# A graph network in one kernel: rings of four and half-block gathers in layer one, and a scatter that waits only for the one eight back

**Profile.** The page is one execution under the profiler, slowest core; times in us unless marked ns, Lnnn a source line. Parts: engine busy times, 40 slices in busy tenths (PEclk is TensorE's granted clock), DMA queues, the critical chain, the costliest instruction groups (busy, mean ns, idle before and its releaser), DMA issues.

```text
span 8973.4 us, 263401 instructions
## 1 busy us (share of the span) xinstructions
PE 6186.7 (69%) x110667; PEld 5573.5 (62%) x110667; DVE 6386.6 (71%) x7053; ACT 3163.2 (35%) x4113; POOL 4261.4 (47%) x4075
## 2 busy tenths in 40 slices
PE   5666556555555555556665667776888885999998
PEld 4556555444444444445544446666888885999997
DVE  7878656655555555545544447886999998999996
ACT  2333222255555555501110111112999894000000
POOL 4445666656555565566666661000444443222221
PEclk8878777687888877857666668987999997999998
DMA  7785111255555655523333333333888885666663
GB/s 129 124 133 95 23 23 24 56 143 141 141 136 143 147 137 139 138 55 94 89 86 82 87 79 105 117 114 107 278 278 279 275 281 168 197 200 199 199 197 104
DMA packets 1224726, 1243.72 MB, mean 139 GB/s; under 512 B 661235, under 2 KB 1017395, under 8 KB 1223733
## 3 DMA queue, kind: packets, MB, share of 16 engines
q1 hardware_dynamic: 846161, 753.26, 30.9%
q10 hardware_dynamic: 274786, 427.06, 17.9%
q0 software_dynamic: 103168, 54.68, 2.7%
HBM read 834.10 MB, written 400.43 MB: 138 GB/s over the span
## 4 chain that ended last, share of the span: by engine, by line
PE 20%; DVE 19%; ACT 17%; issue 17%; another core or an unknown queue 11%; DMA 9%; ACTq 5%; DVEq 3%; SPq 0%; POOL 0%; POOLq 0%
ACT msg_more L1376 6%; ACT agg L1438 6%; PE banks L1607 5%; DMA target_marks<-agg 4%; DMA lo_bc<-source_marks 4%; ACT msg L1390 3%; DVE hot_d L1002 3%; PE banks L1517 3%; DVE msg L1167 3%; PE banks L1636 2%; PE banks L1511 2%; ACTq L1360 2%; DVE msg L1173 2%; ACTq L1379 2%
## 5 line engine op out<-in xcount | busy, mean ns | idle before, releaser
L720 POOL DMA_INDIRECT slot_table<-recs,idx_now x3224 | 3234.3, 1003 | 2001.2 <-issue 1036.1
L732 POOL TENSOR_TENSOR msg<-msg 128x448 f32<-128x448 f32 x728 | 966.4, 1327 | 2460.0 <-DVE msg L1105 1438.6
L1607 PE MATMUL banks<-hot_d,msg 128*96 128x256 bf16 x11466 | 1757.1, 307 | 72.8 <-issue 50.6
L1607 PEld LDWEIGHTS banks<-hot_d,msg 128*96 128x96 bf16 x11466 | 1450.2, 140 | 147.7 <-issue 92.5
L1002 DVE TENSOR_TENSOR hot_d<-lodl,banks 128x2560 bf16<-128x2560 bf16 (+2 forms) x702 | 1123.2, 1600 | 343.9 <-remote 316.8
L1438 ACT CAST agg<-agg 128x3584 fp8e4<-128x3584 bf16 x364 | 1146.6, 3178 | 158.0 <-DMA target_marks<-agg 115.3
L1636 PE MATMUL banks<-parts,lo_bc 128*128 128x32 bf16 x15288 | 546.9, 182 | 685.7 <-issue 406.6
L1615 PE MATMUL banks<-parts,hot_t 128*128 128x96 bf16 x5096 | 390.9, 238 | 875.6 <-ACT msg L1390 667.2
L1636 PEld LDWEIGHTS banks<-parts,lo_bc 128*128 128x128 fp8e4 x15288 | 478.2, 100 | 814.1 <-issue 688.2
L1615 PEld LDWEIGHTS banks<-parts,hot_t 128*128 128x128 bf16 x5096 | 302.8, 115 | 1034.8 <-issue 983.9
L1657 PE MATMUL banks<-x_win,agg 128*128 128x32 bf16 x30576 | 824.9, 177 | 58.7 <-DVE agg L1021 53.0
(11 more groups left out here) (201 smaller groups left out, 9630.5 us busy)
## 6 DMA issues: line engine op xcount, KB each, us to landing
dl_bc<-row_table SPq DMA_DIRECT2D x364, 448.0 KB, 5.2
target_marks<-agg SPq DMA_DIRECT2D x364, 448.0 KB, 3.5
dl_bc<-target_marks SPq DMA_DIRECT2D x364, 448.0 KB, 4.2
lo_bc<-row_table ACTq DMA_DIRECT2D x468, 320.0 KB
slot_table<-zeros SPq DMA_DIRECT2D x52, 1617.0 KB, 12.1
rec_in<-slot_table ACTq DMA_DIRECT2D x364, 231.0 KB
lo_bc<-source_marks ACTq DMA_DIRECT2D x364, 224.0 KB
near<-source_marks SPq DMA_DIRECT2D x364, 224.0 KB
```

The lines of the kernel that those rows point to most:

```text
L720: pool.indirect_dma_start(out=slot_dram[c.number], out_offset=bass.IndirectOffsetOnAxis(ap=idx_now[:, c.slot, g:g + 1], axis=0), in_=recs[ ...
L732: pool.tensor_tensor(msg3[:, n % ring, :, at + D:at + 2 * D], msg3[:, n % ring, :, at:at + D], top3[:, n % ring, :, at:at + D], ALU.subtra ...
L1607: mm = t.matmul(banks[0:3 * D, 6 + blk.par, 0:WIN], rows[:, g, :], hot[:, g // 2, :, g % 2], start=(blk.b == 0 and g == 0), stop=(blk.b == ...
```

**Starting point.**

- time, median of 3 runs: 8942.8 us (8938.78 to 8945.83)
- the profiled execution's own time: 8975.17 us
- its span: 8973.4 us
- PE busy: 6186.7 us (69%)
- DVE busy: 6386.6 us (71%)
- ACT busy: 3163.2 us (35%)
- POOL busy: 4261.4 us (47%)
- scatters, POOL busy: 3234.3 us in 3224, the last at 5442.3 us
- mean granted TensorE clock: 0.823 of full speed

**Task.**

```python
edge_index = jnp.stack([src, dst])
x = _layernorm(x + segment_sum(x[src], dst))                          # layer one
x = _layernorm(x + L1_gnn(x, edge_attr_32, eps, W1, b1, W2, b2))      # layer two
x = _layernorm(x + segment_sum(x[cols] * vals[:, None], rows) @ w)    # layer three
x = _layernorm(x + L3_gnn(x, edge_index, w_src, w_tgt, gate_bias))    # layer four
# inside layer two:
msg = jax.nn.relu(x[src] + edge_attr)
agg = jax.ops.segment_sum(msg, dst, num_segments=n_nodes)
```

**Modification.** In layer one, `hot_t`, `hot_d` and `msg` get four buffers each, laid into tiles that layer one didn't use in full. The gathers of a block go to halves of five groups over a ring of five banks, and each half waits for the copy of the half that had its bank. PE waits for both copies of a block right before it sums it, no longer before the gather two blocks ahead. DVE makes `hot_t` four blocks and `hot_d` two blocks ahead, and the sums of a finished chunk are added at the fourth block of the next, no longer at the second. Each scatter waits for the one eight before it, also across chunks; the signal that a quarter of a chunk's records is spent comes seven scatters later.

```diff
@@ -38,6 +38,7 @@
 WHOLE = (P - 1) // 16 * 16
 RING = 4
 FOUND = 5
+HALF = SBG // 2
 LEAD = 3
 
 
@@ -64,6 +65,7 @@
         self.b = place % self.per_chunk
         self.slot = place % 2
         self.third = self.number % 3
+        self.fourth = place % RING
         self.h0 = self.n * self.b
         self.n = min(self.n, HB - self.h0)
         self.hs = slice(self.h0, self.h0 + self.n)
@@ -203,6 +205,20 @@
         near_now = msg_more[:, 0, :].bitcast(BF16)[:, 0:SBG * P].rearrange("p (s m) -> p s m", s=2)
         near1 = lo_bc[:, 0:HB * P // 2]
         more = lo_bc[:, HB * P // 2:HB * P]
+        spare_words = rec_in[:, :, :, :].rearrange("p b g q -> p (b g q)").bitcast(BF16)
+        hot_d_flat = hot_d[:, :, :, :, :].rearrange("p r a n t -> p (r a n t)")
+        hot_t_flat = hot_t[:, :, :].rearrange("p s m -> p (s m)")
+        msg_flat = msg[:, :, :, :].rearrange("p s g q -> p (s g q)")
+        msg_more_flat = msg_more[:, :, :].rearrange("p s q -> p (s q)").bitcast(BF16)
+        wide_d, wide_t, wide_m = SBG * WIN, SBG * P, SBG * 3 * D
+        piece = lambda flat, first, n: flat[:, first:first + n]
+        windows_of = lambda flat: flat.rearrange("p (a n t) -> p a n t", n=WIN, t=2)
+        hot_d0 = [windows_of(piece(flat, k * wide_d, wide_d)) for flat in (hot_d_flat, spare_words) for k in (0, 1)]
+        hot_t0 = [piece(hot_t_flat, 0, wide_t), piece(hot_t_flat, wide_t, wide_t),
+                  piece(msg_more_flat, wide_t, wide_t), piece(msg_more_flat, 2 * wide_t, wide_t)]
+        msg0 = [flat.rearrange("p (g q) -> p g q", g=SBG) for flat in (
+            piece(msg_flat, 0, wide_m), piece(msg_flat, wide_m, wide_m), piece(hot_t_flat, 2 * wide_t, wide_m),
+            piece(msg_more_flat, 3 * wide_t, wide_m))]
         in_groups = lambda words: words.rearrange("p (g q) -> p g q", g=BG)
         halved = lambda words: words.bitcast(BF16).rearrange("p (g q t) -> p g q t", g=BG, t=2)[:, :, :, 1]
         msg_words = [msg[:, :, :, :].rearrange("p s g q -> p (s g q)").bitcast(F32),
@@ -697,10 +713,6 @@
             pool.affine_select(out=earlier[:, :, :], in_=earlier[:, :, :], compare_op=ALU.is_gt, fill=0.0,
                                base=0, pattern=[[1, G], [0, P]], channel_multiplier=-1).then_inc(numbered, 1)
 
-            def wait_run(c, g):
-                for lane in range(LANES):
-                    pool.wait_ge(scattered[lane], landed(lane, c.number, len(range(lane, g, LANES))))
-
             def scatter_chunk(c, loads):
                 pool.wait_ge(ranked, c.number + 1)
                 pool.wait_ge(recs_in[c.slot], 16 * (len(SPANS) + 1) * c.turn + 16 * loads)
@@ -713,14 +725,13 @@
                 pool.wait_ge(staged, 2 * c.number + 2)
                 for g in range(G):
                     lane = g % LANES
-                    if g and lane == 0:
-                        wait_run(c, g)
-                    if g in (16, 32, 48):
+                    if g >= LANES or c.number:
+                        pool.wait_ge(scattered[lane], landed(lane, c.number, len(range(lane, g, LANES))))
+                    if g - (LANES - 1) in (16, 32, 48):
                         pool.sem_inc(spent, 1)
                     pool.indirect_dma_start(
                         out=slot_dram[c.number], out_offset=bass.IndirectOffsetOnAxis(ap=idx_now[:, c.slot, g:g + 1], axis=0),
                         in_=recs[:, c.slot, g, :], in_offset=None).then_inc(scattered[lane], 16)
-                wait_run(c, G)
 
             for number in range(NCH):
                 scatter_chunk(Chunk(number // 2, number % 2), 4 if number == NCH - 1 else len(SPANS) + 1)
@@ -1009,7 +1020,7 @@
                 dve.wait_ge(gathered[q], blk.number + 1)
                 dve.wait_ge(near_kept, blk.number + 1)
                 by_two = lambda tile: tile.rearrange("p (a t) -> p a t", t=2)
-                v.tensor_tensor(by_two(hot_t[:, blk.slot, 0:blk.n * P]), by_two(lo_bc[:, blk.across]),
+                v.tensor_tensor(by_two(hot_t0[blk.fourth][:, 0:blk.n * P]), by_two(lo_bc[:, blk.across]),
                                 far_p.to_broadcast([P, blk.n * P // 2, 2]), ALU.is_equal).then_inc(hot_t_made[q], 1)
 
             def make_hot_td(blk):
@@ -1041,15 +1052,18 @@
                 v.tensor_copy(banks[:, 5, WIN:WIN + 1], part_two[:, :].bitcast(F32))
                 dve.drain()
                 first = SourceBlock(0, 0)
-                make_hot_t(0, first)
-                make_hot_t(0, first.ahead(1))
+                for k in range(RING):
+                    make_hot_t(0, first.ahead(k))
+                for k in (0, 1):
+                    make_hot_d(0, first.ahead(k), hot_d0[k])
                 for blk, more in source_sweep(dve):
+                    if more >= RING:
+                        make_hot_t(0, blk.ahead(RING))
                     if more >= 2:
-                        make_hot_t(0, blk.ahead(2))
-                    make_hot_d(0, blk, hot_d[:, blk.slot])
-                    if blk.b == 1:
+                        make_hot_d(0, blk.ahead(2), hot_d0[blk.ahead(2).fourth])
+                    if blk.b == 3:
                         add_sums(0, agg, blk.chunk, 1 - blk.par, blk.number + 1)
-                add_sums(0, agg, NCH, 1, SBLOCKS + 2)
+                add_sums(0, agg, NCH, 1, SBLOCKS + 4)
                 dve.drain().then_inc(added[0], 1)
 
             def sum_edges():
@@ -1289,7 +1303,8 @@
                 act.sem_inc(w_out[slot], 16)
                 act.sem_inc(far_out[slot], 16)
                 act.sem_inc(near_out[slot], 16)
-            act.sem_inc(near_kept, 2)
+            act.sem_inc(near_kept, RING)
+            act.sem_inc(taken[0], 1)
             act.sem_inc(far_kept, 4)
 
             def copy_prefixes(c):
@@ -1373,9 +1388,9 @@
 
                     act.wait_ge(hot_t_made[0], blk.number + 1)
                     wait_alone(act, near_out[blk.slot], 16 * (SBPC * blk.turn + blk.place // 2) + 16)
-                    s.copy(near_now[:, blk.slot, 0:blk.n * P // 2].bitcast(F8), hot_t[:, blk.slot, 0:blk.n * P],
+                    s.copy(near_now[:, blk.slot, 0:blk.n * P // 2].bitcast(F8), hot_t0[blk.fourth][:, 0:blk.n * P],
                            saturate=False).then_inc(near_kept, 1)
-                    act.wait_ge(near_kept, blk.number + 3)
+                    act.wait_ge(near_kept, blk.number + RING + 1)
                     act.dma_start(near_dram[bass.ds(blk.chunk, 1), :, halves(blk)].rearrange("c p s -> (c p) s"),
                                   near_now[:, blk.slot, 0:blk.n * P // 2]).then_inc(near_out[blk.slot], 16)
 
@@ -1384,11 +1399,12 @@
                     load_lo(first.ahead(k))
                 keep_near(first)
                 for blk, more in source_sweep(act):
-                    act.wait_ge(gathered[0], blk.number + 3)
+                    act.wait_ge(gathered[0], blk.number + RING + 1)
                     act.wait_ge(summed[0], blk.number + 1)
-                    for j, n in ((0, 5), (1, blk.n - 5)):
-                        s.copy(msg[:, blk.slot, 5 * j:5 * j + n, :].rearrange("p g f -> p (g f)"),
-                               banks[:, 2 * blk.slot + j, 0:3 * D * n]).then_inc(taken[0], 1)
+                    for j, n in ((0, HALF), (1, blk.n - HALF)):
+                        s.copy(msg0[blk.fourth][:, HALF * j:HALF * j + n, :],
+                               banks[:, (2 * blk.place + j) % FOUND, 0:3 * D * n].rearrange("p (g f) -> p g f", g=n)
+                               ).then_inc(taken[0], 1)
                     if more >= 1:
                         keep_near(blk.ahead(1))
                     if more >= SBPC:
@@ -1480,7 +1496,8 @@
         def _(pe):
             t = nc.tensor
             pe.sem_inc(moved_done, 1)
-            for q in range(4):
+            pe.sem_inc(gathered[0], RING)
+            for q in (1, 2, 3):
                 pe.sem_inc(gathered[q], 2)
             pe.wait_ge(numbered, 9)
             pe.wait_ge(lows_made, 1)
@@ -1591,7 +1608,7 @@
             def start_sums(q):
 
                 t.matmul(banks[0:3 * D, 7, 0:WIN], null[0:1, 0:3 * D], null[0:1, 0:WIN], start=True, stop=True
-                         ).then_inc(summed[q], 2)
+                         ).then_inc(summed[q], RING if q == 0 else 2)
 
             def slots_of(blk, g):
                 return slice(g * P, (g + 1) * P)
@@ -1609,22 +1626,25 @@
                 mm.then_inc(summed[q], 1)
 
             def sum_sources():
-                def gather(blk):
+                def gather(blk, taken_before):
                     pe.wait_ge(hot_t_made[0], blk.number + 1)
                     for g in range(blk.n):
-                        mm = t.matmul(banks[:, 2 * blk.slot + g // 5, 3 * D * (g % 5):3 * D * (g % 5 + 1)],
-                                      hot_t[:, blk.slot, slots_of(blk, g)],
+                        if taken_before is not None and g % HALF == 0:
+                            pe.wait_ge(taken[0], taken_before + g // HALF)
```

(13 more changed lines are left out.)

**Predicted.** Layer one was taken as bound by its order, with no engine full, and layer two as slowed by scatters. Gains of 400 and 180 us, about 580 together, gave 8360 us, range 8170 to 8600.

**Outcome.** The kernel now needs 25.9% more time.

The changed kernel takes 11260.89 us (median of 8 runs, 11252.29 to 11269.68) against 8943.84 us for the kernel before beside it. The ratio is 1.2588, 95% interval 1.2574 to 1.2603: 26% slower, where 8360 us was forecast.

A forecast was written before the change was run, and what follows sets the result against it.

The forecast's parts named there:

- The step that failed: Scatters beside all stages: 950.4 us in 316 pauses could go, the new waits being mostly free.
- off the path: The scatters' earlier end by itself gains nothing, since layer two never catches up with them.
- The arithmetic of the scatters' pace: Scatters, 1.67 us each before, cost 1.37 us without pauses.
- the wrong term: Layer two beside scatters: fewer slow chunks gain 200 us, or 150 if the loss goes with the number of scatters.
- The scatters' end: Scatters, which ran from 70 to 5442 us, would end near 4500 us.
- The way to a slower kernel: Unbroken scatters crowd out both layers' loads; layer one gains nothing, layer two needs 65 us a chunk; 9050 us; slower 0.04.
- Layer one: Rings loosen PE's and ScalarE's waits; 3.2 us a block in place of 4.0, about 400 us over 520 blocks.
- Layer two: A chunk takes 51.6 us beside scatters, 31.9 without; an earlier scatter end gains 150 to 200 us.
- Its share beside scatters: Some 1590 us of layer two lay beside scatters before the change: 31 chunks, then 21 quick ones.
- The whole: Whole kernel: 400 + 180, about 580 us faster, 8360 us.

**Why the prediction was wrong.**

**The main cause.** GpSimd's scatters, issued without a break every 1.27 us, hold up PE and ScalarE: from about the eighteenth of a run on PE starts a matmul of 0.32 us only every 2.8 us, waiting for no semaphore. The kernel before gave each run of eight scatters a pause (3.0 us in the mean, 2.1 in its sort), and that pause was what kept PE and ScalarE going. With the new waits alone in the old kernel the time was 11250.63 us, the full loss; with the rings alone it was 8832.86 us. With every new wait kept and only two small memsets of GpSimd behind each scatter, which stretch the step from 1.27 to 1.50 us, it was 8435.99 us. That the spacing of the scatters makes the loss is shown by these runs; by what path it reaches the other engines is not.

**Why it costs 2300 us.** In the sort, ranking the next chunk needs PE's matmuls for the last one, and scattering it needs the ranks. Before, the sort took 1752 us and ran far ahead of the scatters. Now PE crawls until a chunk's 62 scatters are out, so each chunk costs 62 x 1.27 + 19 = 98 us, and the sort 5079 us: +3327. Layers one and two then run without scatters and are 358 and 661 us shorter, which gives part of it back. That sort and scatters wait for each other is not what makes the stall: with the old pauses through the sort and none afterwards the sort took 1771 us, and layer one, for which no scatter waits, 4323.

**The step that failed:** that the 950.4 us of pauses between scatters were lost time, and that taking them away was "off the path" but for the loads of layer two. The sort, for which no change was forecast, went from 1752 to 5079 us. The arithmetic of the scatters' pace was near: the mean was to fall from 1.67 to 1.37 us, and within a chunk it is now 1.27, as it was within a run of eight before; the waits for landings went from 950.4 to 70.1 us. What was missing was the question what the neighbours do in a pause. The clue was at hand and was used for the wrong term: layer two ran 51.6 us a chunk beside scatters and 31.9 without, and the forecast asked whether that loss goes with the time or the number of scatters. It goes with neither: it rises within a run. In the sort of the kernel before 0 of 2883 weight loads of PE came late beside the first three scatters of a run and 29 of 303 beside the eighth; after the change it was 286 of 299 beside the eighteenth to thirty-second. A loss that grows along a run can't be carried over to a longer run by its mean.

**The scatters' end:** 4500 us forecast, 5105 measured. Each chunk waited some 19 us for its ranks, which before, but for the first chunk, were always ready.

**The way to a slower kernel** that was named, scatters that crowd out the loads of the two layers, with 9050 us and a chance of 0.04 for any slower kernel, had the direction and neither the stage nor the means: the DMA engines were 12% busy, and the stall was in the sort. With half of the records in every scatter the kernel took 11347.17 us all the same.

**Layer one:** 400 us were forecast, from waits that rings of four loosen. With the rings alone it went from 2071 to 1813 us (3.5 us a block, 3.2 said), so this term was too large by half. The reading behind it was incomplete as well: the waits for copies were put down to the order with two buffers, but that same order took 1722 us when hardly a scatter ran beside it, against 1713 with the rings. The rings make up for what runs beside layer one, the scatters and the loads of their records: 258 of the 349 us. Which of the two costs layer one those 349 us was not tried by itself.

**Layer two:** right in kind, that it is slow beside scatters and quick without. Free of them it takes 1500 / 52 = 28.8 us a chunk, and with layer one done earlier and the pauses kept it lies beside more of them and gives 136 of the 258 us back. Its share beside scatters was put at 1590 us; by the first block of layer two (3944 us) and the last scatter (5442) it was 1498.

**The whole, once the scatters are spaced:** with the two memsets the kernel was 541 us faster than the one before, near the 580 forecast. That is luck: between the profiled executions the sort gained 226 us, for which nothing was forecast, layer one 158 and layer two 119.

**What to carry to other kernels.**

Before a pause is taken from one engine, count what the others do during it: look at the idle time marked "issue" of PE and ScalarE by its place in the other engine's run, not as a mean. Long rows of GpSimd indirect DMAs beside other work want a little air, here a step of 1.50 us in place of 1.27 (1.30 was not enough), and a filler instruction in GpSimd's own queue gives it. That served better than the pause behind every eight: with the rings in both, 0.94 against 0.986 of the time of the kernel before. A deeper ring that seems to be needed may only be covering for a neighbour; time the stage once without it.

**What the runs showed of the hardware.**

- Indirect DMAs on GpSimd of 0.97 us each at a step of 1.27 or 1.30 us hold up PE and ScalarE. In layer one beside them PE ran 735 matmuls in 2000 us, against 2980 in 500 us without, a factor of 16. At a step of 1.50 us it ran 5275 in 1000 us, against 5966 without. VectorE showed no delay of its own, only waits for the others. Where between 1.30 and 1.50 us it begins wasn't tried.
- The stall sets in from about the fourth scatter of a run (10 of 1465 weight loads late), is all but complete from the eighteenth (286 of 299), and outlasted the last scatter of a chunk by some 8 us. A pause of 2.1 us behind eight scatters clears it, one of 2.1 us behind sixteen doesn't.
- It follows the spacing within a run, not the records and not the mean number of scatters: 53 records a microsecond at steps of 1.20 us stall, 85 at steps of 1.50 don't, and 647 scatters in 1000 us of layer one don't where 637 in closer runs, in the sort, do. These last two moved the same packets of scatters and record loads a microsecond, within 3%. In the sort the means of 1.58 us with pauses and 1.57 us with unbroken runs of 62 were alike too.
- The Trainium skill, "SBUF — State Buffer", section "Who interferes with whom", says that PE and ACT never wait on anyone, and knows contention only between DVE and GpSimd. For the ports to SBUF, of which that page speaks, the trace agrees: PE's matmuls took 0.32 us beside the scatters, within the 0.25 to 0.37 of the kernel before. But PE's starts stood 2.8 us apart for GpSimd's scatters alone, so as a rule for whole engines the sentence doesn't hold here.
- What it is that piles up stays open. The DMA view shows 27 packets of instruction loads in 4000 us of the stalled sort, and its engines at 12%. From 1500 to 4500 us the starts of the matmuls that were held up lie 0.70, 1.40, 2.10, 2.80 or 3.50 us apart (99, 146, 177, 255 and 56 times), multiples of 0.70; the scatters' step was 1.27. No view of the profile shows the path by which the engines get their instructions in a loop.
- The granted TensorE clock was 0.57 in the stalled sort and 0.96 in layer one right behind it. Where layer one crawled, with 735 matmuls in 2000 us, it was 0.50, the lower level of 1.2 GHz throughout. That isn't what was slow: the matmuls there took 0.24 and 0.37 us, and PE stood idle over 2 us on average before each.
- A GpSimd memset of 128x64 floats behind a scatter costs 0.03 us of pace, not its 0.17, since 0.30 us between two scatters were idle anyway; a second, chained one costs 0.20.
